# Four-layer transformer kernel, experts' stage of layer 1: combine weights spread over 64 partitions by DMA instead of by products on TensorE

**Trace summary.** One profiled execution on the slowest core, in us unless ns is written; L12 is line 12 of the kernel. 1 busy time (PEld: TensorE's weight loads), 2 busy tenths in 40 slices (PEclk: granted clock), 3 DMA queues, 4 the chain that ended last, 5 costly groups with the idle time before them and its releaser, 6 DMA issues. The chain is left out here.

```text
span 1601.9 us, 26336 instructions
## 1 busy us (share of the span) xinstructions
PE 1501.0 (94%) x9326; PEld 1219.9 (76%) x9326; DVE 921.9 (58%) x1695; ACT 704.6 (44%) x1099; POOL 276.4 (17%) x287
## 2 busy tenths in 40 slices
PE   5799999899999999999998899999899899998894
PEld 4444444588888888888887788888778788887884
DVE  6778886545555555455556544444466445546556
ACT  5266667234444344443432455555443434343432
POOL 2111100012212122221220222222200112211100
PEclk8899999699999999999998899999999799999997
DMA  7711210111111111111100211111011211101000
GB/s 230 226 31 32 60 30 3 54 40 39 53 45 39 59 39 56 42 39 59 39 27 14 70 41 43 43 46 39 17 53 53 73 40 39 56 29 40 1 1 27
DMA packets 44551, 78.82 MB, mean 49 GB/s; under 512 B 7535, under 2 KB 27509, under 8 KB 43605
## 3 DMA queue, kind: packets, MB, share of 16 engines
q1 hardware_dynamic: 44501, 78.14, 15.9%
HBM read 67.40 MB, written 10.49 MB: 49 GB/s over the span
## 5 line engine op out<-in xcount | busy, mean ns | idle before, releaser
L1238 DVE TENSOR_TENSOR hidden_l<-silu_l,up_l 128x512 f32<-128x512 f32 x176 | 121.1, 688 | 308.4 <-ACT silu_l L1178 308.4
L73 PE MATMUL out_l<-dn_hi_l,h_hi_l 128*128 128x256 f32 x1024 | 295.4, 288 | 0.7 <-POOL dn_lo_l L1665 0.7
L1178 ACT ACTIVATE silu_l<-gate_l 128x512 f32<-128x512 f32 x176 | 105.4, 599 | 427.5 <-PE up_l L75 427.5
L75 PE MATMUL out_l<-dn_hi_l,h_lo_l 128*128 128x256 f32 x1024 | 289.5, 283 | 0.0
L74 PE MATMUL out_l<-dn_lo_l,h_hi_l 128*128 128x256 f32 x1024 | 289.4, 283 | 0.0
L73 PEld LDWEIGHTS out_l<-dn_hi_l,h_hi_l 128*128 128x128 f32 x1024 | 196.3, 192 | 2.8 <-issue 0.8
L74 PEld LDWEIGHTS out_l<-dn_lo_l,h_hi_l 128*128 128x128 f32 x1024 | 196.0, 191 | 2.8
L75 PEld LDWEIGHTS out_l<-dn_hi_l,h_lo_l 128*128 128x128 f32 x1024 | 195.9, 191 | 0.0
L798 DVE TENSOR_REDUCE maxima<-a_scores 128x1 f32<-128x512 f32 x256 | 164.6, 686 | 42.1 <-PE a_scores L736 41.6
L1210 POOL TENSOR_TENSOR gu_lo_l<-gu_raw_l,gu_hi_l 128x1024 fp32r<-128x1024 f32 x42 | 100.9, 2402 | 409.5 <-ACT gu_hi_l L1170 409.5
L1262 DVE SCALAR_TENSOR_TENSOR x_sb<-out_l,cw,x_sb 128x256 f32<-128x256 f32 x352 | 150.0, 478 | 30.5 <-PE out_l L75 24.8
(11 more groups left out here) (366 smaller groups left out, 2813.4 us busy)
## 6 DMA issues: line engine op xcount, KB each, us to landing
gu_raw_l<-w_units SPq DMA_DIRECT2D x44, 512.0 KB, 4.0
dn_raw_l<-w_units SPq DMA_DIRECT2D x44, 256.0 KB, 2.7
k_stack<-k_stacks SPq DMA_DIRECT2D x8, 768.0 KB, 5.8
up_raw_l<-w SPq DMA_DIRECT2D x40, 128.5 KB, 2.1
dn_raw_l<-w SPq DMA_DIRECT2D x40, 128.0 KB, 2.1
phi_a<-fside SPq DMA_DIRECT2D x8, 512.0 KB, 3.2
k_stacks<-kq_parts SPq DMA_DIRECT2D x8, 384.0 KB, 2.6
q_stack<-q_stacks SPq DMA_DIRECT2D x8, 384.0 KB, 6.3
```

What stands on the lines that cost most here:

```text
L73: pe.matmul(out, lhs[0], rhs[0], start=start, stop=False, skip_group_check=True)
L75: return pe.matmul(out, lhs[1], rhs[0], start=False, stop=stop, skip_group_check=True)
L1178: act.activation(silu[:, q % 2, :], gate[:, q % 2, :], ACT.Silu).then_inc(silu_done, 1)
L1238: dve.tensor_tensor(hidden[:, q % 2, :], silu[:, q % 2, :], up[:, q % 2, :], ALU.mult).then_inc(hidden_done, 1)
```

**Old kernel.**

- median of 3 runs: 1605.73 us
- the profiled execution, its own time: 1603.94 us
- its span, first to last instruction: 1601.9 us
- mean granted TensorE clock: 0.954 of full
- PE busy over the span: 1501.0 us (94%)
- DVE, ACT, POOL busy: 921.9, 704.6, 276.4 us
- experts' stage: from about 885 to 1152 us

**Task.**

```python
probs = jax.nn.softmax(xf @ router_w + router_b, axis=-1)
tw, ti = jax.lax.top_k(probs, K)                  # K = 8 of E = 64
tw = tw / jnp.sum(tw, axis=-1, keepdims=True)
def body(acc, p):                                 # one expert e; D = 256, H = 64
    h = jax.nn.silu(xf @ W1 + B1) @ W2 + B2
    cw = jnp.sum(jnp.where(ti == e, tw, 0.0), axis=-1)
    return (acc + cw[:, None] * h, None)
# shared experts: silu(xf @ SW1 + SB1) @ SW2 + SB2, summed, added to the routed sum
```

**Modification.** The weights no longer pass through bf16 parts or through PE. `turn_weights` moves to the place of `turn_parts` (after period 5), `copy_weights` to the place of `copy_parts`; `split_parts`, `turn_parts`, `copy_parts`, the `select` matrix, its load and the 64 products are gone. SP stores `cwT` (64 rows x 1024, 256 KB) in a DRAM tensor `cw_rows`, waits for that, and from then on loads for each expert unit two rows of it, each repeated over 64 partitions, into one of two buffers `spread` (two DMAs of 256 KB). DVE waits for both and multiplies silu by `spread`, in SBUF, in place of `weight`, in PSUM. In the loop, SP waits for `hidden_done` of the unit two before, whose buffer it refills. The routed experts are now paired in their natural order. The down projection is as before.

```diff
@@ l1_router
-    parts = sb("cw_parts", [P, TC, 2, 3, HALF], BF16)
...
-    def turn_parts(pe):
-        pe.wait_ge(parts_done, 1)
-        pe.wait_ge(ready, 1)
-        for h in range(2):
-            for c in range(TC):
-                last = pe.transpose(banks.bitcast(BF16)[0:3 * HALF, h, c * P:(c + 1) * P],
-                                    parts[:, c, h, :, :].rearrange("p a e -> p (a e)"), g.ident16[:, :])
-            last.then_inc(parts_turned, 1)
-
     def turn_weights(pe):
+        pe.wait_ge(kept, 1)
         for c in range(TC):
-            if c % 4 == 0:
-                pe.wait_ge(r.parts_copied, c // 4 + 1)
             last = pe.transpose(banks[0:E1, c // 4, c % 4 * P:(c % 4 + 1) * P], exps[:, c, :], g.ident[:, :])
         last.then_inc(cw_turned, 1)
...
-    def copy_parts(act):
-        for h in range(2):
-            act.wait_ge(parts_turned, h + 1)
-            act.activation(r.cw_partsT[:, h, :], banks.bitcast(BF16)[0:3 * HALF, h, :], ACT.Copy).then_inc(r.parts_copied, 1)
-
     def copy_weights(act):
         act.wait_ge(cw_turned, 1)
+        act.wait_ge(ready, 1)
         act.activation(r.cwT[0:E1, :], banks[0:E1, :, :], ACT.Copy).then_inc(r.cw_copied, 1)
...
-        divide(dve)
-
-    def split_parts(dve):
...
+        own.link(dve.tensor_reduce(total[:, :], exps[:, :, :], X, ALU.add))
+        own.link(dve.reciprocal(total[:, :], total[:, :]))
+        dve.tensor_tensor(exps[:, :, :], exps[:, :, :], total[:, :].rearrange("p (c o) -> p c o", o=1).to_broadcast(wide), ALU.mult).then_inc(kept, 1)
@@ l1_experts_phase
-        select = sb("select", [3 * E1 // 2, PAIRS1 // 2, P], BF16)
+        spread = two("spread", [P, T])
...
-                sp.dma_start(select[:, :, :], d["select"]).then_inc(b2_loaded, 16)
-                with sp.Fori(0, (N - 2) // 2) as i:
+
+                def load_spread(m, pair, s):
+
+                    for j in range(2):
+                        sp.dma_start(spread[s][j * H1:(j + 1) * H1, :],
+                                     g.cw_rows[bass.ds(2 * pair + j, 1), :].to_broadcast([H1, T])).then_inc(spread_loaded[s], 16)
+
+                def load_unit(m, s):
+
+                    sp.wait_ge(up_lo_done, m - 1)
+                    load_up(m, s)
+                    sp.wait_ge(dn_lo_done, m - 1)
+                    load_dn(m, s)
+
+                for m in range(2, NS):
+                    load_unit(m, m % 2)
+                sp.wait_ge(router.cw_copied, 1)
+                sp.dma_start(g.cw_rows[:, :], router.cwT[0:E1, :]).then_inc(rows_stored, 16)
+                sp.wait_ge(rows_stored, 16)
+                for m in (NS, NS + 1):
+                    load_spread(m, m - NS, m % 2)
+                    load_unit(m, m % 2)
+                with sp.Fori(0, (N - NS - 2) // 2) as i:
                     for s in range(2):
-                        sp.wait_ge(up_lo_done, 2 * i + s + 1)
-                        load_up(2 * i + s + 2, s)
-                        sp.wait_ge(dn_lo_done, 2 * i + s + 1)
-                        load_dn(2 * i + s + 2, s)
+                        m = NS + 2 + 2 * i + s
+                        load_unit(m, s)
+                        sp.wait_ge(hidden_done, Q * (m - 1))
+                        load_spread(m, 2 + 2 * i + s, s)
...
-                            if pair is not None:
-                                pe.wait_ge(hidden_done, Q * n + q - 1)
-                                last = pe.matmul(weight[:, q, :], select[:, bass.ds(pair, 1), :].rearrange("p o m -> p (o m)"),
-                                                 router.cw_partsT[:, s, t], start=True, stop=True)
                             last.then_inc(up_done, 1)
...
-                periods(pe, period, {0: router.take_logits, 5: router.turn_parts, 6: router.turn_weights, 7: add_biases})
+                periods(pe, period, {0: router.take_logits, 5: router.turn_weights, 7: add_biases})
...
-                periods(act, period, {1: router.exponentials, 5: router.copy_parts, NS - 1: last_copies})
+                periods(act, period, {1: router.exponentials, 5: router.copy_weights, NS - 1: last_shared})
...
                     if not is_shared(n):
+                        dve.wait_ge(spread_loaded[s], 32 * (uses - NS // 2))
                         for q in range(Q):
...
-                            dve.tensor_tensor(hidden[:, q, :], silu[:, q, :], weight[:, q, :], ALU.mult).then_inc(hidden_done, 1)
+                            dve.tensor_tensor(hidden[:, q, :], silu[:, q, :], spread[s][:, q * 512:(q + 1) * 512], ALU.mult).then_inc(hidden_done, 1)
...
-                periods(dve, period, {0: router.shift_logits, 2: router.find_largest, 3: router.keep_largest, 4: router.split_parts})
+                periods(dve, period, {0: router.shift_logits, 2: router.find_largest, 3: router.keep_largest})
@@ four_layers
+        g.cw_rows = nc.dram_tensor("cw_rows", [E1, T], F32, kind="Internal").ap()
@@ _arrange
-            pair, half = divmod(n - len(shared), 2)
-            e = half * (E1 // 2) + 2 * pair
+            e = 2 * (n - len(shared))
```

More of the change, by code:

```diff
@@ L1453, in keep_largest @@
         own.link(dve.tensor_tensor(exps[:, :, :], exps[:, :, :], left[:, :, :], ALU.subtract))
-        divide(dve)
-    def split_parts(dve):
[L1457 to L1460, removed]
-        own.link(dve.tensor_copy(parts[:, :, :, 1, :], rest))
-        dve.tensor_tensor(parts[:, :, :, 2, :], rest, parts[:, :, :, 1, :], ALU.subtract).then_inc(parts_done, 1)
+        own.link(dve.tensor_reduce(total[:, :], exps[:, :, :], X, ALU.add))
+        own.link(dve.reciprocal(total[:, :], total[:, :]))
+        dve.tensor_tensor(exps[:, :, :], exps[:, :, :], total[:, :].rearrange("p (c o) -> p c o", o=1).to_broadcast(wide), ALU.mult).then_inc(kept, 1)
     r.on_sync, r.on_gpsimd = on_sync, on_gpsimd
-    r.take_logits, r.turn_parts, r.turn_weights = take_logits, turn_parts, turn_weights
-    r.exponentials, r.copy_parts, r.copy_weights = exponentials, copy_parts, copy_weights
-    r.shift_logits, r.find_largest, r.keep_largest, r.split_parts = shift_logits, find_largest, keep_largest, split_parts
+    r.take_logits, r.turn_weights = take_logits, turn_weights
+    r.exponentials, r.copy_weights = exponentials, copy_weights
+    r.shift_logits, r.find_largest, r.keep_largest = shift_logits, find_largest, keep_largest
     return r
@@ L1492, in l1_experts_phase @@
         b2 = sb("b2", [E1 + ES1, D])
-        select = sb("select", [3 * E1 // 2, PAIRS1 // 2, P], BF16)
+        spread = two("spread", [P, T])
         up = ctx.enter_context(nc.psum_tensor("up_l1", [P, 2, 512], F32))
-        weight = ctx.enter_context(nc.psum_tensor("weight_l1", [P, 2, 512], F32))
+        routing = ctx.enter_context(nc.psum_tensor("routing_l1", [P, 2, 512], F32))
         out = ctx.enter_context(nc.psum_tensor("out_l1", [P, TC // 2, 2, D], F32))
@@ L1507, in l1_experts_phase @@
         bank_done, added = sem("bank_done"), sem("added")
+        rows_stored, spread_loaded = sem("cw_rows_stored"), [sem("spread_loaded0"), sem("spread_loaded1")]
         down_free = sem("down_free")
         norm = normaliser(nc, ctx, g, "l1", out[:, :, :, :].rearrange("p (h k) j e -> p h k (j e)", h=2))
-        router = l1_router(nc, ctx, g, d, weight[:, :, :])
+        router = l1_router(nc, ctx, g, d, routing[:, :, :])
         def periods(eng, period, steps):
             for n in range(NS):
-                period(n, n % 2, n // 2 + 1, (n + 1) // 2 + 1, None)
+                period(n, n % 2, n // 2 + 1, (n + 1) // 2 + 1)
                 if n in steps:
@@ L1520, in periods @@
             with eng.Fori(0, (N - NS) // 2 - 1) as i:
-                period(NS + 2 * i, 0, NS // 2 + i + 1, NS // 2 + i + 1, i)
-                period(NS + 2 * i + 1, 1, NS // 2 + i + 1, NS // 2 + i + 2, i)
-            period(N - 2, 0, N // 2, N // 2, PAIRS1 // 2 - 1)
-            period(N - 1, 1, N // 2, None, PAIRS1 // 2 - 1)
-            period(N, 0, None, None, None)
+                period(NS + 2 * i, 0, NS // 2 + i + 1, NS // 2 + i + 1)
+                period(NS + 2 * i + 1, 1, NS // 2 + i + 1, NS // 2 + i + 2)
+            period(N - 2, 0, N // 2, N // 2)
+            period(N - 1, 1, N // 2, None)
+            period(N, 0, None, None)
         def is_shared(n):
@@ L1590, in add_biases @@
                 def add_biases(pe):
[L1592 removed]
+                    pe.wait_ge(b2_loaded, 16)
                     pe.wait_ge(router.cw_copied, 1)
@@ L1674, in _, with period @@
             def _(dve):
-                def period(n, s, uses, next_uses, pair):
+                def period(n, s, uses, next_uses):
                     if uses is None:
@@ L2386, in _arrange @@
     a["b2"] = np.concatenate([i["L1_ffn_b2"], i["L1_ffn_sb2"]], axis=0)
-    select = np.zeros((3, E1 // 2, PAIRS1 // 2, P), np.float32)
-    for pair in range(PAIRS1 // 2):
-        for j in range(2):
-            select[:, 2 * pair + j, pair, j * H1:(j + 1) * H1] = 1.0
```

(2 more changed lines are left out.)

16 lines of the change are left out of this document (6 added, 10 removed).

**Outcome.** Faster: a run takes 1.1% less time than it did.

| | before | after |
|---|---|---|
| time, median (lowest to highest) | 1605.88 us (1605.65 to 1606.43, 4 runs) | 1587.85 us (1586.43 to 1593.07, 4 runs) |
| profiled execution, own time | 1603.9 us | 1586.43 us |
| its span | 1601.9 us | 1584.6 us |
| PE busy | 1501.0 us | 1483.6 us |
| read from HBM | 67.4 MB | 83.8 MB |

The ratio is 0.9893, 95% interval 0.987 to 0.9916: the change makes the kernel 1.1% faster. The forecast was 1589.8 us, with 1587 to 1600 as its range.

The account below looks back on a forecast made before the run. PE, busy throughout the loop, was taken to bound the kernel. Removing products (14.7 us), transposes (0.9) and a bias wait (0.3) saves 15.9 us with the loads hidden: 1589.8 us from the 1605.7 median, range 1587 to 1600.

Parts of the forecast that it names:

- The products: Loop over expert units: taking the weight products off PE saves 0.46 us a unit, 14.7 us over 32 units.
- The router's part: Ahead of the loop: 16 transposes of the parts go, 0.87 us, and the bias products' wait for ACT's copy, 0.26 us.
- The start: Before unit 8: store, first spread loads and up_raw come early enough for PE; cost 0, at worst 2 us.
- The landing: Spread loads, issue to arrival: taken as 3.2 us from phi's load; binds only from 5.9 us.
- The chain: Loop: buffer freed, SP issues, landing, multiply take 5.4 us plus the landing and must fit two units, 11.3 us; cost 0.
- The collision: DVE's multiply with two SBUF sources against POOL: up_lo waits about 0.4 us, the second multiply about 0.2; hidden.
- The clock and heavy DMA: Loop: PE keeps clock 1.00 and matmul starts 0.23 us apart under 139 GB/s of DMA; cost 0.
- The slower one: Spread loads: all 16 DMA engines reading the same 4 KB of DRAM slow the queue; 1624 us, chance 0.12.
- The partial loss: Loop: a landing between 5.9 and 6.9 us, or added waits, takes part of the gain; 1597.5 us, chance 0.09.

Follow-up runs that it names:

- the idle pair: Changed kernel with each pair of spread loads preceded by the same pair into unread buffers, all issued after the down weights: 1604.95 us, ratio 1.0002 to before.

**Why the prediction was right.**

Every step of the sum can be read off, and its main term was tested by an experiment of its own.

- **The products**: forecast 32 x 0.46 = 14.7 us. Measured 14.48 + 0.46 = 14.94; putting them back, with nothing else, brought the loop to 190.13 us again. That is shown, not argued. The small difference is the 0.23 read to two digits: 14.48 / 62 is 0.234.
- **The router's part**: forecast 0.87 + 0.26 = 1.13 us, measured 1.45 from unit 5 to unit 8. Unit 7 starts 0.79 us closer to unit 6, 6.54 us behind it before and 5.75 after: the float32 transposes no longer stand behind unit 6. The eight now stand ahead of it, 0.79 us where the sixteen of the parts took 0.87; with these 0.08 the transposes give the 0.87 of the forecast. The biases start 5.66 us behind unit 7 in place of 6.16, which is 0.50 where 0.26 was forecast. The 0.26 was a misreading: it is the idle time behind the modelled end of the last matmul, and the price of a wait, like that of a matmul, is the distance between starts. The last 0.08 lies between the biases and unit 8 (3.34 and 3.26 us); no run explains it.
- **The start**: store issued 933.01 (forecast about 934.1), spread 936.08, up_raw 937.28 (938.3). ACT waited 1.7 us for up_raw once and PE for nothing of it. Cost 0, as forecast.
- **The landing**: mis-sized. Taken as 3.2 us from phi, measured 3.9 (3.5 to 5.2). The estimate of 4.7 by the Trainium skill (SBUF — State Buffer, Door 1: the DMA port swizzle) was too much; it added the fixed 2 us to a rate of 196 GB/s that is stated for a whole transfer of 1 MiB, fixed part and all. One load of distinct rows onto 128 partitions came at 3.4. The choice did not touch the sum, since 5.9 us was the limit.
- **The chain**: its parts were confirmed by the idle pair, with SP's issues at 0.6 to 0.77 us where 0.53 was forecast. In the changed kernel the first part is 1037.83 - 1033.91 = 3.92 us in place of 4.16, and the turn 3.92 + 0.17 + 0.61 + 0.6 + 3.9 = 9.2 us of 11.3. The room is 2.1 us at the median landing, in place of the 2.7 of the forecast, and 0.8 at the longest. What the forecast didn't have is that the load behind the spread is the tighter one: up_raw, issued at 1040.42, lands in 3.4 us at the median of the loop, and ACT takes it at 1044.94, 1.1 us later. The idle pair showed that it is this load which stops PE first.
- **The collision**: up_lo +0.28 us (forecast about 0.4), hidden; the second multiply was not delayed (forecast 0.2), as it starts 1.24 us after the first and up_lo ends just after it has begun. The Trainium skill (SBUF — State Buffer, Who interferes with whom) states an exclusive lock, in which the order of issue decides who is blocked. The traces agree, but for some 0.13 us of overlap that cost nothing; the forecast took the whole overlap.
- **The clock and heavy DMA**: 1.00 in the loop at 135 GB/s, and still at 226 GB/s.

**The rivals.** The slower one fell by its own cause: all engines reading one row costs 0.6 us of landing at most. Its outcome is near, though, by another cause: the same bytes, described as one load with two outer rows, gave 53 GB/s and a kernel 10% slower than before. That the two loads of the changed kernel each have 64 as their outermost count was no part of the forecast; in this it had luck. The partial loss is near too: one more pair of loads in the late order takes the whole gain, through up_raw, which this rival had named.

The median, 1587.85 us, lies inside the range of 1587 to 1600 and just under the forecast's own 1588 to 1592. The gain in medians, 18.0 us, is over the forecast's 15.9. Of the surplus 0.5 is in the terms above, the rest in stages that the change doesn't touch, which wander by some us between executions of either kernel.

**What to carry to other kernels.**

Where one engine is busy all of a loop, its own starts give the price of each instruction to a hundredth, and moving one to an idle DMA queue gains exactly that, as long as the chain of buffer freed, queue order, landing and use stays under its units. Write that chain down with the queue's own waits in it, and for the loads that stand behind the new one too: issued behind a wait that they don't need (here dn_lo), the same 1.31 MB a unit cost 16 us, and nothing ahead of it. And look at the outermost count of a load's access pattern: 64 or 128 ran on all engines, 2 on two.

**What had not been expected.**

- The kernel before spans 1602.37 to 1608.54 us over 17 runs, where its first four had stayed within 0.8 us. The mean granted clock goes with it: 0.953 to 0.955 in the nine executions up to 1604.61 us, 0.950 to 0.952 in the six above 1606.
- Loads onto 64 partitions take more engine time for the same bytes: a share of 0.50 at 135 GB/s (0.54 at 134 with distinct rows), 0.42 at 134 as one load onto 128 partitions (0.41).
- Of a VectorE operation with two SBUF sources and a GpSimd operation that overlap, the one that starts later is lengthened, by the overlap less some 0.13 us (0.28 of 0.40, 0.05 of 0.19). With one of VectorE's sources in PSUM it is lengthened by next to nothing (0.74 against 0.73 us).
- TensorE lost nothing to DMA at a share of 0.98 and 226 GB/s in SBUF writes: 175.65 us with and without.
